# Cross-attention with a top-k search: secant weights per pair of tiles, row maxima behind the third correction, scores ahead of values, a shorter check

### What is the reference?

```python
# per batch b (4), head h (16), query q (256): keep the 800 largest of 1601 scores
Q, K, V = heads(layernorm(x) @ Wq.T + bq), heads(ctx @ Wk.T + bk), heads(ctx @ Wv.T + bv)   # d_k = 8
scores = einsum('bhqd,bhkd->bhqk', Q, K) / sqrt(8)
top, idx = top_k(scores, 1601 // 2)
attn = zeros_like(scores).at[..., idx].set(softmax(top))
x = x + einsum('bhqk,bhkd->bhqd', attn, V) @ Wo.T + bo
# then a feed-forward layer with 8 experts (argmax routing), gelu, residual, layernorm
x = x + ffn(layernorm(x))
```

### What does the change do?

`weigh`, `after_first` and `after_second` now work on one pair of tiles (two columns) and are called twice, each before the correction of its pair or right behind it. On GpSimd the row maxima (`highest`) go from ahead of the second correction to behind the third; on the DMA-issuing engine their store and loads go behind the loads of the next group. On TensorE the scores of the fourth tile stand ahead of the first pair's values. In the check, the sum over four marks is made by four more one-column products, so that VectorE converts once where it converted, reduced and converted again.

```diff
--- before.py
+++ after.py
@@ -102,7 +102,6 @@
         seg8 = sb("seg8", [P, G])
         bad = sb("bad", [P, G])
         bad2 = sb("bad2", [P, G])
-        badf = sb("badf", [1, 1])
         badi = sb("badi", [1, G + 1], I32)
         mx = sb("mx", [P, 2, G])
 
@@ -331,7 +330,7 @@
             return ps[:, 4 + x % XB, :]
 
         def ps_bad(g):
-            return ps_x(g * 2 * XN)[0:1, 0:G]
+            return ps_x(g * 2 * XN)[0:1, 0:G + 1]
 
         CHAIN = [0, 1, 2, 6]
         UP = [0, 0, 4, 0]
@@ -470,12 +469,12 @@
 
             for s in range(NG + 4):
                 on = stages(s)
-                if on[1]:
-                    highest(s - 1)
                 if on[5]:
                     stacked(2 * s + 2)
                     stacked(2 * s + 3)
-                else:
+                if on[1]:
+                    highest(s - 1)
+                if not on[5]:
                     epilogue_loads(s)
 
             for b in range(B):
@@ -511,15 +510,16 @@
                 pool.drain()
                 pool.tensor_tensor(top_hl[:, :, 1], top_w[:], top_hl[:, :, 0], ALU.subtract).then_inc(s_tw, 1)
 
-            def weigh(f, stiff):
-
-                pool.tensor_tensor(i_off[:], f, f, ALU.mult)
-                pool.drain()
-                pool.tensor_scalar(i_off[:], i_off[:], stiff, None, ALU.add)
-                pool.drain()
-                pool.tensor_tensor(i_off[:], i_off[:], c_neg[:], ALU.pow)
-                pool.drain()
-                pool.tensor_tensor(w_off[:], f, i_off[:], ALU.mult)
+            def weigh(f, stiff, h):
+
+                k = col(h * QT, QT)
+                pool.tensor_tensor(i_off[:, k], f[:, k], f[:, k], ALU.mult)
+                pool.drain()
+                pool.tensor_scalar(i_off[:, k], i_off[:, k], stiff, None, ALU.add)
+                pool.drain()
+                pool.tensor_tensor(i_off[:, k], i_off[:, k], c_neg[:, k], ALU.pow)
+                pool.drain()
+                pool.tensor_tensor(w_off[:, k], f[:, k], i_off[:, k], ALU.mult)
                 pool.drain()
 
             def first_step(g, h):
@@ -530,11 +530,12 @@
                     pool.tensor_scalar(trial[:, col(t)], sgn[0][:, col(t)], nunit[:, col(t)], base[:, col(t)],
                                        ALU.mult, ALU.add).then_inc(s_thr[1], 1)
 
-            def after_first(g):
-
-                pool.tensor_scalar(f_off[:], sgn[0][:, col(g * G, G)], -1.0, AIMED, ALU.mult, ALU.add)
-                pool.drain()
-                weigh(f_off[:], STIFF0)
+            def after_first(g, h):
+
+                k = col(h * QT, QT)
+                pool.tensor_scalar(f_off[:, k], sgn[0][:, col(g * G + h * QT, QT)], -1.0, AIMED, ALU.mult, ALU.add)
+                pool.drain()
+                weigh(f_off, STIFF0, h)
 
             def gains(f, h):
 
@@ -560,10 +561,11 @@
                 pool.tensor_tensor(slope[:, k], gain[:], unit[:, c], ALU.mult)
                 pool.drain()
 
-            def after_second(g):
-
-                pool.tensor_tensor(goal[:], trial[:, col(g * G, G)], unit[:, col(g * G, G)], ALU.add)
-                weigh(f_at[:], STIFF1)
+            def after_second(g, h):
+
+                c, k = col(g * G + h * QT, QT), col(h * QT, QT)
+                pool.tensor_tensor(goal[:, k], trial[:, c], unit[:, c], ALU.add)
+                weigh(f_at, STIFF1, h)
 
             def third_step(g, h):
 
@@ -633,9 +635,14 @@
             for s in range(NG + 4):
                 on = stages(s)
                 if on[1]:
-                    first_step(s - 1, 0)
-                    first_step(s - 1, 1)
-                    after_first(s - 1)
+                    for h in range(2):
+                        first_step(s - 1, h)
+                        after_first(s - 1, h)
+                    second_step(s - 1, 0)
+                    second_step(s - 1, 1)
+                    for h in range(2):
+                        after_second(s - 1, h)
+                        third_step(s - 1, h)
                     highest(s - 1)
                 if s == NG:
                     pool.wait_ge(s_ex, 16 * B)
@@ -643,12 +650,6 @@
                         pool.tensor_tensor(xb[h].rearrange("p (n d) -> p n d", n=QT),
                                            xb[h].rearrange("p (n d) -> p n d", n=QT),
                                            bob[:].unsqueeze(1).broadcast_to([P, QT, D]), ALU.add).then_inc(s_exb, 1)
-                if on[1]:
-                    second_step(s - 1, 0)
-                    second_step(s - 1, 1)
-                    after_second(s - 1)
-                    third_step(s - 1, 0)
-                    third_step(s - 1, 1)
                 if on[2]:
                     settle(s - 2)
                 if s == NG:
@@ -964,7 +965,10 @@
                 pe.wait_ge(s_badr, g + 1)
                 if g >= 1:
                     pe.wait_ge(s_exp, g * 2 * XN - XB + 1)
-                pe.matmul(ps_bad(g), ones[:], bad[:], start=True, stop=True).then_inc(s_badc, 1)
+                pe.matmul(ps_bad(g)[:, 0:G], ones[:], bad[:], start=True, stop=True)
+                for k in range(G):
+                    mm = pe.matmul(ps_bad(g)[:, G:G + 1], ones[:], bad[:, k:k + 1], start=(k == 0), stop=(k == G - 1))
+                mm.then_inc(s_badc, 1)
 
             def scores(s, k):
                 t = s * G + k
@@ -1105,10 +1109,10 @@
                 exps(6, 9)
                 if s >= NG:
                     early_parts(s, 1)
+                if on[0]:
+                    scores(s, 3)
                 if on[3]:
                     values_of(s - 3, 0)
-                if on[0]:
-                    scores(s, 3)
                 exps(9, 12)
                 if on[3]:
                     add_parts(s - 3, 0)
@@ -1477,10 +1481,7 @@
 
             def verify(g):
                 dve.wait_ge(s_badc, g + 1)
-                dve.tensor_copy(badi[:, 0:G], ps_bad(g))
-                dve.tensor_reduce(badf[:], ps_bad(g), AX.X, ALU.add)
-                dve.drain()
-                dve.tensor_copy(badi[:, G:G + 1], badf[:])
+                dve.tensor_copy(badi[:], ps_bad(g))
                 dve.drain()
                 rows = dve.value_load(badi[0:1, G:G + 1], min_val=0, max_val=G * MOST)
                 with dve.If(rows > 0):
```

### Where does the old version spend its time?

How to read it: one execution, slowest core, us unless ns; L and a number is a source line. 1 busy time by engine, 2 the same in 40 slices (tenths; PEclk the granted TensorE clock), 3 DMA queues, 4 the chain that set the end, 5 groups by cost and what they waited for, 6 DMA issues and landing times. The chain is left out here.

```text
span 1473.0 us, 21854 instructions
## 1 busy us (share of the span) xinstructions
PE 955.4 (65%) x5768; PEld 572.0 (39%) x5768; DVE 1122.7 (76%) x2975; ACT 1121.0 (76%) x1676; POOL 908.5 (62%) x2394
## 2 busy tenths in 40 slices
PE   5842366777666666676666776646666666446898
PEld 4620233333333333333333333323333333324676
DVE  3657788888888888888888888799888888627132
ACT  2348889898888888888998888858989898562221
POOL 3016877777777777777777777768777777433100
PEclk9955556555555555555555555556565555556999
DMA  5621111111111111111111111101111111200000
GB/s 142 222 72 15 15 16 16 16 16 16 16 16 16 16 16 16 15 16 16 16 16 16 16 16 16 16 8 16 16 16 16 15 16 16 52 16 8 6 5 11
DMA packets 74138, 37.42 MB, mean 25 GB/s; under 512 B 44660, under 2 KB 67320, under 8 KB 73992
## 3 DMA queue, kind: packets, MB, share of 16 engines
q1 hardware_dynamic: 73992, 35.84, 13.2%
HBM read 27.95 MB, written 7.87 MB: 24 GB/s over the span
## 5 line engine op out<-in xcount | busy, mean ns | idle before, releaser
L702 ACT ACTIVATE signs<-arena,trial 128x1601 int8<-128x1601 f32 x512 | 829.4, 1627 | 118.9 <-POOL trial L558 72.1
L931 PE MATMUL ps<-qst,kst 74*128 74x256 bf16 (+1 forms) x832 | 329.6, 400 | 236.1 <-DVE drop L1502 141.6
L934 PE MATMUL ps<-ident_b,drop 128*128 128x128 bf16 (+1 forms) x1664 | 333.7, 303 | 0.0
L1285 DVE MAX8 cand<-y 128x8 f32<-128x200 f32 (+1 forms) x1024 | 287.5, 355 | 9.9 <-issue 0.4
L713 ACT ACTIVATE arena<-ps 128x512 f32<-128x512 f32 (+1 forms) x448 | 225.9, 558 | 89.2 <-PE ps L934 89.1
L1471 DVE TENSOR_SCALAR_CACHE_REDUCE arena<-ps,shift 128x1601 f32<-128x1601 f32 x128 | 240.2, 1877 | 64.1 <-PE ps L978 63.8
L949 PE MATMUL ps<-arena,V_all 128*9 128x256 f32 (+1 forms) x1664 | 214.0, 606 | 79.8 <-ACT arena L713 58.3
L934 PEld LDWEIGHTS ps<-ident_b,drop 128*128 128x128 bf16 (+1 forms) x1664 | 237.9, 143 | 47.8
L1279 DVE SCALAR_TENSOR_TENSOR y<-arena,trial 128x1601 f32<-128x1601 f32 x128 | 245.7, 1919 | 7.7 <-ACT signs L702 7.5
L978 PE MATMUL ps<-kst,qst 72*128 72x512 bf16 (+1 forms) x512 | 188.7, 520 | 94.7 <-DVE arena L1471 66.8
L931 PEld LDWEIGHTS ps<-qst,kst 74*128 74x128 bf16 (+1 forms) x832 | 120.2, 144 | 280.7 <-issue 128.8
(11 more groups left out here) (192 smaller groups left out, 1271.3 us busy)
## 6 DMA issues: line engine op xcount, KB each, us to landing
kst<-k_parts SPq DMA_DIRECT2D x192, 75.0 KB
k_parts<-arena SPq DMA_DIRECT2D x12, 400.2 KB, 4.2
arena<-in_ctxT SPq DMA_DIRECT2D x4, 800.5 KB
arena<-in_ctx SPq DMA_DIRECT2D x4, 768.0 KB
qst<-q_parts SPq DMA_DIRECT2D x192, 12.0 KB
q_parts<-arena SPq DMA_DIRECT2D x36, 64.0 KB, 1.6
qst<-tops SPq DMA_DIRECT2D x128, 0.5 KB
V_all<-in_W SPq DMA_DIRECT2D x1, 1536.0 KB
```

Source lines behind the costliest of these rows:

```text
L702: act.activation(signs[:, k, :], S_at(g, k), ACT.Sign, bias=trial[:, col(t)], scale=-1.0, accum_out=sgn[r % 2][:, col(t)]).then_inc(s_cnt[ ...
L931: pe.matmul(ps_x(x)[0:m, q:q + L], kst[0:3 * PART + 2, n % HR, c * P:c * P + m], qst[0:3 * PART + 2, n % HR, :], start=True, stop=False)
L934: mm = pe.matmul(ps_x(x)[0:m, q + t * P:q + t * P + P], drop[h * QT + t][:, c * P:c * P + m], ident_b[:], start=False, stop=(t == QT - 1))
L1285: dve.max(cand[:, k, 8 * i:8 * i + 8], y[k % 2][:, i * SEG:e])
```

### How fast was the old version?

| what | before |
|---|---|
| measured, median of 3 | 1476.16 us |
| the profiled execution's own time | 1474.76 us |
| span of the profile | 1473.0 us |
| busy: TensorE matmul, VectorE, ScalarE | 955.4 us (65%), 1122.7 us (76%), 1121.0 us (76%) |
| busy: GpSimd | 908.5 us (62%) |
| granted TensorE clock, mean | 0.607 |
| GpSimd, power in `weigh` (L520), 4 columns | 47 in the window 300 to 1200 us, mean 1152 ns |
| GpSimd, other operations of `weigh` (L516, L518) | means 200 and 280 ns |
| GpSimd, last product of `weigh` (L522) | mean 769 ns in the first weighing, 228 ns in the second |
| GpSimd, first operation of the row maxima (L508) | mean 1478 ns |

### What happened to the run time?

Change in run time: +1.2%.

The changed kernel takes 1492.74 us (median of 4 runs, 1492.31 to 1494.93) against 1475.22 us for the kernel before beside it: ratio 1.0123, 95% interval 1.0102 to 1.0143. It is slower by 17.5 us.

The account below looks back on a forecast made before the run. GpSimd was taken to set the stage: 34.4 + 3.4 = 37.8 us, with up to 0.9 us more holds about 38.4 us; 30 stages by plus 0.8 us is plus 24 us, giving 1500 us, between 1455 and 1525.

Parts of the forecast that it names:

- The mechanism: On GpSimd: splitting both weighings lengthens its loop to 37.8 us, already more than the 37.56 us stage.
- The free time: GpSimd's wait for the second pair's first count, about 3.1 us per stage, leaving 34.4 of 37.5 us worked or held.
- The added work: On GpSimd, both weighings done twice on half the columns: plus 3.4 us per stage.
- the power halves with its columns: In GpSimd's weighing: if the 1.04 us power for four columns halves, two half weighings cost about 4.2 us.
- More holds: On GpSimd beside VectorE's selects or masks: without the wait, up to 0.9 us more of a hold is exposed.
- 30 like stages: Over the whole kernel: 30 stages by plus 0.8 us is plus 24 us.
- VectorE's gain: On VectorE: the 2.0 us wait for the fourth tile's scores goes, but turns into waits for the check and corrections.
- The rival way: Holds fall on GpSimd's drains or shorter operations; loop near 36.5 us, kernel about 1445 us; 0.27 for faster by over 0.3%.

### Why was the prediction right?

The forecast was 1500 us, between 1455 and 1525, because GpSimd would become the engine that sets the stage; measured are 1492.7 us against 1475.2 us.

**The main cause: weighing each pair by itself gives GpSimd more work than it had free time.** With whole weighing (all four tiles at once) put back into the changed kernel it took 1441.4 us, 51.3 us less; with only the split weighing put into the kernel before, it took 1511.6 us, 36.7 us more than before. The rest of the change is a gain of about 33 us (1441.4 against 1474.9 us), which the split more than eats. The mechanism was forecast; the size came out close in part by luck, as shown below.

**The free time was read rightly.** The forecast took the 3.1 us per stage in which GpSimd waited for the second pair's first count as all of its free time. Three idle additions on GpSimd (about 1.05 us) left the steady stage of the kernel before at 37.58 us against 37.54, and lengthened that of the changed kernel from 37.87 to 39.26 us. That separates an engine with slack from the one that sets the pace. The wait itself fell to 1.1 us in all from 300 to 1200 us.

**The added work was forecast as 3.4 us, and is about 3.6 us in the weighings.** The first weighing takes 2.67 us whole and 4.56 us in two halves, the second 2.45 and 4.20 us, from start to start, with the time taken out by which its operations were held. The whole second weighing of the kernel before begins and ends with these rows of GpSimd:

```profile
742.27 0.20 POOL L565 TENSOR_TENSOR goal<-trial,unit 128x4 f32<-128x4 f32 x1
...
744.72 0.19 POOL L572 TENSOR_SCALAR f_off<-sgn 128x2 f32<-128x2 f32 x1 [0.16 <-issue]
```

The forecast assumed that the power halves with its columns. It went from 1.04 to 0.71 us only, and the other operations stayed at about 0.2 us, each followed by a drain (an instruction that waits until the one before has finished), so that the next starts 0.34 to 0.37 us after it: the cost of such operations lies mostly in their number.

**More holds hardly came, and this term was mis-sized.** The forecast held that GpSimd without its wait would be held up to 0.9 us more by VectorE's masks and selects, and put 0.6 us of it into its sum (38.4 against 34.4 + 3.4 = 37.8 us). Two of the holds in the kernel before, in the second correction (0.20 us otherwise) and in the picks of the settling (1.18 us otherwise):

```profile
738.99 1.77 POOL L552 TENSOR_TENSOR f_u<-f_at,unit 128x2 f32<-128x2 f32 x1
...
753.70 2.58 POOL L604 TENSOR_TENSOR pick<-pick 128x88 f32<-128x88 f32 x3
```

What operations took beyond their undisturbed length sums to 7.9 us in one stage before (first step 0.90, power 0.24, product of the weighing 0.63, row maxima 1.39, second correction 1.57, picks 1.40, threshold 1.72) and to 7.6 us in one stage after (1.11, 0.61, 0.60, 0.94, 1.43, 1.36, 1.56): other operations are hit, the sum is nearly the same. These are one stage each, and the one after, 37.35 us, is among the shortest. Over all 17 steady stages, each operation counted against the shortest times of its kind, the wait fell from 3.2 to 0.2 us, the holds went from 8.3 to 8.5 us, and all else that GpSimd did from 26.0 to 29.2 us. So the holds grew by 0.2 us and not by 0.6, the work by 3.2 us in all (the weighings by 3.6 us, other stretches were 0.4 us shorter), and the steady stage became 37.87 us and not 38.4.

One such hold in the changed kernel: the trial of a second correction started at 748.94 us and took 2.08 us (0.65 us otherwise) while VectorE selected from 748.61 to 750.49 us. The Trainium skill, page "SBUF — State Buffer", section "SBUF: two separate sides", says that VectorE and GpSimd take a shared pair of ports by an exclusive lock for a whole instruction, when VectorE has two SBUF inputs (and the GpSimd operation reads SBUF) or a two-port mode. The trace agrees: the select has its two large inputs in SBUF, the memory on the chip, and the trial ended 0.53 us after it. Where a move of scores out of PSUM ran beside GpSimd, it held nothing: a product of the weighing at 744.35 us in the kernel before kept its 0.20 us.

**That the total was only 7 us too high is in part luck.** The forecast was 0.8 us in each of 30 like stages. The 17 steady stages lost 0.33 us each, 5.6 us in all where the forecast has 13.6; the early and late stages lost 10.9 us where 13 stages by 0.8 us are 10.4, but they did so in another way: they had less free time. In GpSimd's timeline of the kernel before, from one first step to the next, the stages that start at 165, 201 and 237 us and at 1005, 1041 and 1077 us hold a wait for the second pair's count of 0, 2.1, 1.9, 0, 2.2 and 2.0 us in place of 3.2. Why they had less was not tried. Of these rows the first is a stage without a wait, its four operations in one go, and the other two are the next stage with its wait:

```profile
165.36 1.46 POOL L530 TENSOR_SCALAR trial<-sgn,nunit,base 128x1 f32<-128x1 f32 x4
...
200.83 0.67 POOL L530 TENSOR_SCALAR trial<-sgn,nunit,base 128x1 f32<-128x1 f32 x2
...
203.60 2.05 POOL L530 TENSOR_SCALAR trial<-sgn,nunit,base 128x1 f32<-128x1 f32 x2 [2.11 <-ACT signs L702]
```

These six stages grew by 2.6, 1.1, 1.1, 3.1, 1.6 and 0.8 us, 10.4 of the 17.5 us. The split makes the early loss too: from the third to the fourth negation of the row maxima on VectorE it took 41.6 us before, 45.7 us after, 47.5 us with the split alone, and 41.6 us in the changed kernel with whole weighing.

**VectorE's gain did turn into a wait, as forecast.** Its wait of 2.0 us per stage for the fourth tile's scores went to nothing, its wait for the check rose from 1.4 to 4.0 us, as the marks come from GpSimd. ScalarE's wait for the second correction stayed (1.7 and 1.8 us per stage), and that for the third rose from 1.0 to 1.8 us.

**The rival way, a time near 1445 us because the holds fall on GpSimd's drains or on shorter operations, did not happen.** The kernel reaches such a time without the split, 1441.4 us, but then GpSimd has less work and not fewer holds. The scores' order alone gave about 23 us, and the row maxima's place with the one conversion about 34 us; both together gave no more than the larger, and in all three GpSimd has 1.5 to 1.9 us per stage left. What limits the kernel there was not tried.

### What carries over to other kernels?

When work on a small helper engine is split so that its results come sooner, count the operations more than the columns, and set their sum against that engine's idle time, stage by stage: here the weighings' added 3.6 us met 3.1 us in a steady stage and 0 to 2.2 us in six others. An engine at 62% busy over the span can be one step from setting the pace: in the steady stages GpSimd was busy for 74% (469.8 of 638.1 us) and in use for 92% (34.4 of 37.5 us), since drains and the short gaps beside them are not in the busy share. A few idle operations on the suspected engine, in the kernel before and after, show which of them has slack.

### What did the runs show of the hardware that was not expected?

- GpSimd's power on two columns takes 0.71 us and on four 1.04 us undisturbed, so halving the columns saves a third; products and additions take 0.19 to 0.24 us at either width.
- GpSimd's time lost to VectorE's selects and masks was nearly constant, 8.3 us per steady stage before and 8.5 us after, although the operations and their places had changed. That the selects and masks are what holds it rests on their overlap in time: 7.8 and 8.0 us of it fall on operations that run beside one.
- The granted TensorE clock from 300 to 900 us was 0.55 of full speed before, 0.58 after and 0.60 with whole weighing, a mean of the levels 1.2 and 2.4 GHz near the lower one. The changed kernel was slower than the one before at the higher clock, so the clock isn't what it lost by.
